# A two-layer graph network on one core: the first MLP layer cut into seven pieces and placed between the last block products

## The chip, the core and the metric

One core of one Trainium2 chip runs the whole network in one launch. The metric is the device time of the launch in microseconds (us); lower is better. TensorE is called PE below, VectorE DVE, ScalarE ACT, GpSimd POOL and SyncE SP, as in the profile. Lines such as L1056 are lines of the kernel before.

## The reference

There are 3125 nodes with 128 features and 53125 edges sorted by destination. Two residual layers follow each other, each with a layer norm:

```python
# layer 0: relational convolution with 32 edge types and 8 bases
msg  = sum_b((x[src] @ weight[b]) * w_comp[etype][:, b]) * norm
x1   = layernorm(x + relu(segment_sum(msg, dst) + bias))
# layer 1: graph isomorphism layer with an MLP
neigh = segment_sum(x1[src] + edge_attr, dst)
h   = ((1 + eps) * x1 + neigh) @ W1 + b1                  # 128 -> 256
h   = relu((h - mean(h, 0)) * rsqrt(var(h, 0) + 1e-5) * gamma + beta)   # batch norm over the nodes
out = layernorm(x1 + h @ W2 + b2)
```

## The kernel before

Nodes lie along the free axis in 128-partition tables. `sums[:, B]` is the table of the layer-1 aggregate, 128 features by 3125 nodes; `x1_t` holds x1 with features on partitions. Six chunks of 512 nodes and a rest of 53 make up the node axis (`CHUNKS` is 6).

Most of the time goes into a long stage over the edges, which makes the sums of layer 0 and counts of neighbours (an adjacency table in DRAM), and finishes layer 0 chunk by chunk. What the change touches is the end.

**Final blocks.** The edges are cut into 13 blocks. The neighbour sum of a block is a chain of products of x1 (three bf16 parts) with the block's counts: `final_products(n)` on PE, through `block_products` (L1056), 15 matmuls of 264 columns for each of the last 13 entries of `FINALS`, one for each block, after seven shorter "fills" of 12 matmuls for blocks that lagged. DVE adds each result from its PSUM bank into a sliding window of `sums[:, B]` in `add_block` (L1466): two adds for a block, each at an offset that is loaded from a table into registers first (L1454). The order on PE and on DVE is the order of `FINALS`. A bank is used again once the add that emptied it is done; six banks rotate (`FINAL_BANKS`). After the third of the 13 blocks DVE also adds the bias b2 to the whole of `x1_t` (`bias_x1`, L1563).

**First MLP layer.** When all adds are done (`round_done[1]`), PE multiplies W1 with `sums[:, B]`, chunk by chunk (`into_hidden`, L1186: two f32 products for a chunk, into banks 0 and 1 or 2 and 3 in turn). ACT adds b1 and copies each product to `hidden` in SBUF (`keep_hidden`, L892). DVE takes the batch-norm statistics of each (`hidden_stats`, L1646). All three run as loops over the chunks. A pair of banks is filled again when ACT has copied it.

**After it.** DVE joins the statistics (`bn_aggr`, L1652), a short chain of small operations on DVE and ACT gives scale and shift, ACT applies them with a ReLU (`relu_hidden`, L903), and PE multiplies with W2 (`into_out`, L1205) into seven output banks into which `x1_into_out` (L1197) has put x1 by products with the identity. Before: five chunks of `x1_into_out` follow the first layer at once, the last two come after the first chunk of `into_out`. Then DVE and ACT take the second layer norm (L1665, L1668, L1682) and SP stores.

A flag, worked out on DVE at the start, sends the program to a slower path (the `Else` of every engine's `If(wide < 1)`) when the edges don't have the expected shape. The code of the first MLP layer stands behind that `If`, shared by both paths.

Of the kernel before, what the change touches and what calls it, by code (L numbers as in the profile page):

```python
# [5 lines left out]
F32 = mybir.dt.float32  # L6
# [3 lines left out]
ALU = mybir.AluOpType  # L10
# [5 lines left out]
P = 128  # L16
# [18 lines left out]
def gnn_resnorm_kernel(nc, x, src, dst, edge_attr, etype, norm, weight, w_comp, bias0,  # L35
# [117 lines left out]
    FINAL_BANKS = (7, 3, 4, 6, 5, 1)  # L153
# [19 lines left out]
    with ExitStack() as ctx:  # L173
# [48 lines left out]
        ranges = (U - 1, U - 1, U, U, LOOPED, 8, PAIRS)  # L222
# [114 lines left out]
        hidden = sums[:, 0:2, 0:N]  # L337
# [408 lines left out]
        def _(act):  # L746
# [79 lines left out]

            places = [None] * GU
            with act.If(wide < 1):
# [24 lines left out]
                for k, n in LATE_CHUNKS:  # L853
                    keep_x1_columns(k, n)

# [25 lines left out]
            with act.If(wide > 0):  # L881
                wide_slots(0)
                act.wait_ge(round_done[0], 1)
                act.wait_ge(weights_in, 16 * 12)
                chunk_pipeline(act, relu_agg, deviations(0), keep_x1)
                wide_slots(1)
            act.wait_ge(weights_in, 16 * 12)

            def keep_hidden(k, s, n):
                act.wait_ge(hidden_mm, k + 1)  # L890
                for j in range(2):
                    nc.scalar.activation(hidden[:, j, span(k, n)], psum[:, 2 * s + j, 0:n], ACT.Identity,  # L892
                                         bias=b1_col[:, j:j + 1]).then_inc(hidden_ready, 1)

            chunk_pipeline(act, keep_hidden)
# [4 lines left out]
            def relu_hidden(k, n):  # L900
                for j in range(2):
                    units = hidden[:, j, k * CHUNK:k * CHUNK + n]
# [20 lines left out]
        def _(pe):  # L923
# [62 lines left out]
            wide = read_flag(pe, ENGINE.PE)  # L986

            def narrow_sums():
# [110 lines left out]
                def final_products(n):  # L1099
                    b, first, last = FINALS[n]  # L1100
                    bank = FINAL_BANKS[n % len(FINAL_BANKS)]
# [3 lines left out]
                    if n >= len(FINAL_BANKS):  # L1105
                        pe.wait_ge(nbr_added, BLOCK * (NRUNS + n + 1 - len(FINAL_BANKS)))
# [5 lines left out]
                    block_products(bank, tiles)  # L1112

# [9 lines left out]
                for n in range(len(FILLS), len(FINALS)):  # L1123
                    final_products(n)
# [50 lines left out]
            with pe.Else():  # L1175
# [4 lines left out]
                wide_round(1)  # L1180
            pe.wait_ge(weights_in, 16 * 12)

            def into_hidden(k, s, n):
                pe.wait_ge(hidden_ready, k * 2 + 2)
                for j in range(2):
                    last = nc.tensor.matmul(psum[:, 2 * s + j, 0:n], w1_sb[:, j * P:(j + 1) * P],  # L1186
                                            sums[:, B, span(k, n)], start=True, stop=True)
                last.then_inc(hidden_mm, 1)

            pe.wait_ge(round_done[1], 1)  # L1190
            chunk_pipeline(pe, into_hidden)
            def x1_into_out(k, n):
                if OUT_BANKS[k] < 4:
                    pe.wait_ge(hidden_ready, 18 if OUT_BANKS[k] < 2 else 16)
                for i, rows in tiles_of(n):
                    first = k * CHUNK + i * P
                    nc.tensor.matmul(psum[0:rows, OUT_BANKS[k], i * P:(i + 1) * P], x1_t[:, first:first + rows],  # L1197
                                     ident[:, :], start=(i == 0), stop=False)

            def into_out(k, n):  # L1200
                for j in range(2):
                    pe.wait_ge(relu_ready, 2 * k + j + 1)
                    for i, rows in tiles_of(n):
                        first = k * CHUNK + i * P
                        product = nc.tensor.matmul(psum[0:rows, OUT_BANKS[k], i * P:(i + 1) * P],  # L1205
                                                   hidden[:, j, first:first + rows], w2_sb[:, j, :],
# [3 lines left out]
            pe.wait_ge(x1_biased, 1)  # L1210
# [9 lines left out]
        def _(dve):  # L1220
# [96 lines left out]
            for k in range(2):  # L1317
# [22 lines left out]
                                           unit_row[:, 0:U:PU], ALU.add, ALU.subtract)  # L1340
# [376 lines left out]
```

## Time and profile before

| | us |
|---|---|
| median of 3 runs | 667.16 |
| lowest, highest | 665.38, 667.47 |
| profiled execution, its own time | 668.43 |
| its span, first to last instruction | 666.6 |

The mean granted clock of PE over the span is 0.87 of full speed. The share of busy time in the span is 81% for PE, 74% for DVE and 44% for ACT, but these are means over stages that differ; the change concerns the last 65 us.

### The profile page before, as it was taken

To read this page: it belongs to the slowest core of one execution; us is meant where nothing else is said; L and a number is where in the kernel's file an instruction comes from. 1 tells how busy PE (TensorE), PEld (TensorE's weight loads), DVE (VectorE), ACT (ScalarE), POOL (GpSimd) and SP (SyncE) were. 2 spreads that over 40 slices of the span, in tenths; PEclk is the share of its full clock that TensorE was granted. 3 is DMA by queue.
4 is the path that set the end of the run, shared out by engine and by line. 5 is a ranking of instruction groups with operands and counts; after the bars stand their busy time and mean duration, and the time that the engine had idled before them with its cause. 6 is when DMAs were issued, how large, how long until landed. Compare 5 with 4: busy or idle time off the path is not lost.

```text
span 666.6 us, 13302 instructions
## 1 busy us (share of the span) xinstructions
PE 538.1 (81%) x3971; PEld 452.7 (68%) x3971; DVE 496.4 (74%) x1866; ACT 294.7 (44%) x672; POOL 415.0 (62%) x434
## 2 busy tenths in 40 slices
PE   4777776898768597778787678798679999999893
PEld 3466766868668376666566566677569789868573
DVE  6999878878978768888757878858886476545456
ACT  9736555656663455545434444445531000000274
POOL 6777777777777777777757566657657777200000
PEclk9979767686788788687899598898779999999998
DMA  5414566655556546568556367746658675670003
GB/s 126 117 53 116 161 175 189 195 158 167 169 170 185 163 139 182 156 185 259 157 146 216 105 188 212 221 145 205 206 151 272 224 243 152 214 267 2 2 1 97
DMA packets 97035, 108.21 MB, mean 162 GB/s; under 512 B 10805, under 2 KB 81446, under 8 KB 96962
## 3 DMA queue, kind: packets, MB, share of 16 engines
q1 hardware_dynamic: 80898, 79.25, 39.3%
q0 software_dynamic: 13312, 27.29, 14.2%
q10 hardware_dynamic: 2752, 0.79, 0.5%
q8 instruction: 34, 0.56, 0.4%
q14 instruction: 39, 0.32, 0.1%
HBM read 81.73 MB, written 25.56 MB: 161 GB/s over the span
## 4 chain that ended last, share of the span: by engine, by line
PE 39%; DVE 32%; issue 8%; DMA 7%; ACT 6%; DVEq 5%; SPq 1%; ACTq 0%
PE psum L1056 13%; PE psum L1002 9%; DVE etype_hot L1391 7%; DMA adjacency<-adj_flat 7%; PE psum L1008 6%; PE psum L1032 5%; DVE etype_hot L1388 5%; DVE sums_flat L1512 5%; PE psum L1023 4%; DVE adj_flat L1482 3%; DVE weighted L1310 3%; ACT adj_flat L781 2%; ACT adj_flat L807 2%; DVE adj_flat L1286 2%; DVEq L1485 1%
## 5 line engine op out<-in xcount | busy, mean ns | idle before, releaser
L717 POOL DMA_INDIRECT gathered_flat<-in_x_dram,src_i x416 | 412.7, 992 | 155.7 <-issue 92.1
L1002 PE MATMUL psum<-weighted,gathered_flat 128*128 128x160 f32 (+1 forms) x832 | 162.1, 325 | 7.2 <-issue 4.9
L781 ACT ACTIVATE adj_flat<-zero_col 128x450 f16<-128x450 f32 x208 | 108.9, 582 | 125.8 <-DMA adjacency<-adj_flat 115.3
L1002 PEld LDWEIGHTS psum<-weighted,gathered_flat 128*128 128x128 f32 x832 | 144.4, 223 | 18.9 <-issue 17.1
L1023 PE MATMUL psum<-etype_hot 128*128 128x300 f16 (+2 forms) x624 | 110.3, 299 | 50.4 <-DVE etype_hot L1391 25.4
L1512 DVE TENSOR_TENSOR sums_flat<-psum,sums_flat 128x180 f32 x208 | 71.6, 344 | 89.5 <-PE psum L1008 57.6
L1391 DVE TENSOR_SCALAR etype_hot<-iota_key,key_t 128x300 f16<-128x300 f16 (+1 forms) x416 | 136.1, 330 | 0.0
L1008 PEld LDWEIGHTS psum<-hot,attrs 128*128 128x128 f32 x832 | 127.2, 219 | 0.0
L1008 PE MATMUL psum<-hot,attrs 128*128 128x20 f32 (+1 forms) x832 | 122.8, 264 | 0.0
L1023 PEld LDWEIGHTS psum<-etype_hot 128*128 128x128 f16 x624 | 67.8, 130 | 66.1 <-DVE etype_hot L1391 36.5
L807 ACT ACTIVATE adj_flat<-psum 128x475 f32 x182 | 107.5, 591 | 0.2 <-issue 0.2
L1388 DVE TENSOR_SCALAR etype_hot<-iota_key,gathered_flat 128x128 f16<-128x128 f16 x416 | 102.1, 245 | 0.1
L805 ACT ACTIVATE gathered_flat<-psum 128x25 f16<-128x25 f32 x182 | 34.8, 191 | 107.8 <-PE psum L1023 73.5
L1056 PE MATMUL psum<-sums_flat 128*128 128x264 f16 x570 | 74.7, 290 | 8.9 <-DVE sums_flat L1466 8.8
L1310 DVE TENSOR_TENSOR weighted<-hot,coef 128x640 f32<-128x640 f32 x104 | 72.5, 738 | 1.8
L1056 PEld LDWEIGHTS psum<-sums_flat 128*128 128x128 bf16 x570 | 57.6, 103 | 23.5 <-issue 12.4
L1482 DVE TENSOR_TENSOR adj_flat<-gathered_flat,adj_flat 128x25 f16 x182 | 47.7, 265 | 22.7 <-DVE adj_flat L1482 18.7
L1056 PE MATMUL psum<-coef,sums_flat 128*128 128x264 f16 x330 | 48.7, 306 | 8.1 <-DVE sums_flat L1466 8.0
L1466 DVE TENSOR_TENSOR sums_flat<-psum,sums_flat 128x132 f32 x130 | 38.1, 293 | 22.4 <-DVE sums_flat L1466 6.5
L1032 PE MATMUL psum<-sums_flat,gathered_flat 128*128 128x512 f32 (+1 forms) x112 | 50.7, 587 | 5.0 <-DVE sums_flat L1466 5.0
L1056 PEld LDWEIGHTS psum<-coef,sums_flat 128*128 128x128 bf16 x330 | 35.0, 109 | 17.9 <-issue 10.1
L1032 PEld LDWEIGHTS psum<-sums_flat,gathered_flat 128*128 128x128 f32 x112 | 19.7, 202 | 20.1 <-issue 20.0
(144 smaller groups left out, 342.3 us busy)
## 6 DMA issues: line engine op xcount, KB each, us to landing
attrs<-in_edge_attr_dram SPq DMA_DIRECT2D x51, 512.0 KB
adjacency<-adj_flat SPq DMA_DIRECT2D x26, 900.0 KB, 5.0
sums_flat<-adjacency SPq DMA_DIRECT2D x13, 576.0 KB, 8.2
gathered_flat<-in_x_dram,src_i POOLq DMA_INDIRECT x416
coef<-adjacency SPq DMA_DIRECT2D x23, 288.0 KB, 7.0
sums_flat<-adjacency SPq DMA_DIRECT2D x5, 648.0 KB, 8.5
sums_flat<-adjacency SPq DMA_DIRECT2D x9, 288.0 KB, 7.3
out_dram<-gathered_flat SPq DMA_DIRECT2D x6, 256.0 KB
```

The costliest lines, as they stand in the source:

```text
L717: pool.indirect_dma_start(gathered[:, t % (RING * GROUP), :], None, x[:, :], bass.IndirectOffsetOnAxis(src_i[:, t:t + 1], 0)).then_inc(gat ...
L781: piece = nc.scalar.activation(adj_ring[:, s, j * size:(j + 1) * size], zero_col[:, 0:1].to_broadcast([P, size]), ACT.Copy)
L807: nc.scalar.activation(target[:, :, bass.ds(places[u % GU] + 1, WIN - 1)], counts[:, :, 1:WIN], ACT.Copy).then_inc(counts_copied, 1)
L1002: nc.tensor.matmul(ps[:, 0:B, STARTS[i]:STARTS[i] + WIDTHS[i]], gathered[:, (u * UNIT + i) % (RING * GROUP), 0:F], weighted_tiles(s, i)[:, ...
L1008: last = nc.tensor.matmul(ps[:, B, STARTS[i]:STARTS[i] + WIDTHS[i]], attrs[:, s * GROUP + j, :], hot_tiles(s, i)[:, u % GU, :], start=(i = ...
L1023: last = nc.tensor.matmul(adj_counts(u)[:, :, lo:hi], low_hot[:, u % KEYRING, i, :], source[:, :, lo - STARTS[i]:hi - STARTS[i]], start=(i ...
L1032: product = nc.tensor.matmul(bank, w_base[:, b, :], sums[:, b, k * CHUNK:k * CHUNK + n], start=(b == 0), stop=(b == B - 1))
L1056: product = nc.tensor.matmul(psum[:, bank, 0:BLOCK * SPAN], x1_part(k, c)[:, i * F:(i + 1) * F], counts[:, :, 0:SPAN], start=(h == tiles[0 ...
L1310: last = nc.vector.tensor_tensor(weighted_tiles(s % 2, i), hot_tiles(s % 2, i).unsqueeze(2).to_broadcast([P, HALF, B, n]), coef[:, g * GRO ...
L1388: nc.vector.tensor_scalar(low_hot[:, u % KEYRING, i, :], iota_key[:, 0:P], low_t[:, t:t + 1], None, ALU.is_equal)
L1391: last = nc.vector.tensor_scalar(key_hot[:, u % KEYRING, i, 0:n], iota_key[:, 0:n], key_t[:, t:t + 1], None, ALU.is_equal)
L1512: nc.vector.tensor_tensor(window, unit_psum(u), window, ALU.add).then_inc(added, 1)
```

## The change

The first layer moves into the narrow path and is cut into seven pieces of nodes: 0 to 512, 512 to 1024, 1024 to 1536, 1536 to 2048, 2048 to 2560, 2560 to 2816, 2816 to 3125. Piece k may start when the adds through block `COVERED[k]` (2, 4, 6, 8, 10, 11, 12) are done, since later blocks don't touch its nodes; two new entries in the flag's table test that.

- PE: after the products of blocks 3, 5, 7, 9 and 11 come pieces 0 to 4; after those of block 12 comes piece 5, then one chunk of `x1_into_out`, then piece 6, then the six other chunks of `x1_into_out`.
- ACT: the copies of the seven pieces follow the copies of x1, without a loop. The second half of `hidden` moves to the SBUF of the adjacency ring.
- DVE: the statistics of pieces 0 to 3 follow the adds of blocks 4, 6, 8 and 10; those of pieces 4 and 5 follow the add of block 11; then come the add of block 12 and the statistics of piece 6.
- The 13 blocks use bank 3 once and then 4, 6, 5 and 7 in turn; a product waits for the add of the last earlier user of its bank.

```diff
-    FINAL_BANKS = (7, 3, 4, 6, 5, 1)
+    FINAL_BANKS = [(7, 3, 4, 6, 5, 1)[n % 6] for n in range(len(FILLS))] + [3] + [(4, 6, 5, 7)[b % 4] for b in range(BLOCKS - 1)]
+    PIECE_AT = [k * CHUNK for k in range(CHUNKS)] + [(CHUNKS - 1) * CHUNK + CHUNK // 2, N]
+    PIECES = len(PIECE_AT) - 1
+    COVERED = [2 * k + 2 for k in range(CHUNKS - 1)] + [BLOCKS - 2, BLOCKS - 1]
...
-        hidden = sums[:, 0:2, 0:N]
+        hidden_rows = (sums[:, 0, 0:N], adj_flat.bitcast(F32)[:, 0:N])
...
+                act.wait_ge(weights_in, 16 * 12)
+                for i in range(2):
+                    act.wait_ge(adj_out[i], 16 * BLOCKS)
+                for k in range(PIECES):
+                    keep_hidden(*piece(k))
...
+                def piece_into_hidden(k):
+                    pe.wait_ge(nbr_added, BLOCK * (NRUNS + len(FILLS) + COVERED[k] + 1))
+                    pe.wait_ge(own_added, CHUNKS + 1)
+                    pe.wait_ge(x1_kept, CHUNKS + 1)
+                    into_hidden(*piece(k))
...
-                for n in range(len(FILLS), len(FINALS)):
-                    final_products(n)
+                for b in range(BLOCKS - 1):
+                    final_products(len(FILLS) + b)
+                    for k in range(CHUNKS - 1):
+                        if b == COVERED[k] + 1:
+                            piece_into_hidden(k)
+                final_products(len(FILLS) + BLOCKS - 1)
+                piece_into_hidden(PIECES - 2)
+                pe.wait_ge(x1_biased, 1)
+                x1_into_out(1, CHUNK)
+                piece_into_hidden(PIECES - 1)
+                for k, n in ALL_CHUNKS:
+                    if k != 1:
+                        x1_into_out(k, n)
...
-            pe.wait_ge(round_done[1], 1)
-            chunk_pipeline(pe, into_hidden)
...
-            for k, n in ALL_CHUNKS[0:CHUNKS - 1]:
-                x1_into_out(k, n)
             for k, n in ALL_CHUNKS:
-                if k == 1:
-                    for late in LATE_CHUNKS:
-                        x1_into_out(*late)
                 into_out(k, n)
...
+            nc.vector.scalar_tensor_tensor(
+                excess[7], iota_win[0:1, 1:CHUNKS], float(CHUNK),
+                unit_row[:, span_units * (COVERED[0] + 1):span_units * (COVERED[CHUNKS - 2] + 1) + 1:2 * span_units],
+                ALU.mult, ALU.subtract)
+            nc.vector.tensor_scalar(excess[8], unit_row[:, span_units * (BLOCKS - 1):span_units * (BLOCKS - 1) + 1], -1.0,
+                                    float(PIECE_AT[PIECES - 1]), ALU.mult, ALU.add)
...
-                    add_block(NRUNS + n, FINAL_BANKS[n % len(FINAL_BANKS)], block_bases(b))
+                    add_block(NRUNS + n, FINAL_BANKS[n], block_bases(b))
                     if n == len(FILLS) + 2:
                         bias_x1()
+                    for k in range(CHUNKS - 1):
+                        if n >= len(FILLS) and b == min(COVERED[k] + 2, BLOCKS - 2):
+                            hidden_stats(*piece(k))
+                    if n >= len(FILLS) and b == BLOCKS - 2:
+                        hidden_stats(*piece(PIECES - 2))
+                hidden_stats(*piece(PIECES - 1))
                 dve.wait_ge(nbr_added, BLOCK * (NRUNS + len(FINALS)))
...
-            chunk_pipeline(dve, hidden_stats)
```

## Rows read from the trace of the kernel before

**Rows 1.** Chain that ended last, 602 us on: start us, us, what.
```profile
602.01 22.04 PE psum L1056 x195
...
625.46 1.97 PE psum L1186 x4
...
640.60 0.56 DVE bn_mv L1652 x2
...
643.17 2.05 PE psum L1205 x16
645.22 1.25 PE psum L1197 x10
```

**Rows 2.** Timeline of DVE: start us, us, instruction, count [idle before <-releaser].
```profile
611.40 0.74 DVE L1466 TENSOR_TENSOR sums_flat<-psum,sums_flat 128x132 f32 x2 [0.46 <-DVE sums_flat L1466]
612.05 1.84 DVE L1563 TENSOR_SCALAR sums_flat<-sums_flat,b_col 128x3125 f32<-128x3125 f32 x1
613.80 0.73 DVE L1466 TENSOR_TENSOR sums_flat<-psum,sums_flat 128x132 f32 x2
...
624.56 0.73 DVE L1466 TENSOR_TENSOR sums_flat<-psum,sums_flat 128x132 f32 x2 [0.46 <-DVE sums_flat L1466]
...
648.49 0.89 DVE L1665 BATCH_NORM_STATS2 ln_part<-psum 128x6 f32<-128x128 f32 x4 [1.92 <-PE psum L1205]
```

**Rows 3.** Line L1454 from 598 to 640 us: durations in ns, min/median/max.
```profile
L1454 DVEq TENSOR_LOAD <-base_row x20: 507/510/514, 598.3 to 623.8; - x20
```

**Rows 4.** Timeline of all engines inside the first MLP layer.
```profile
631.59 0.19 PEld L1186 LDWEIGHTS psum<-sums_flat,gathered_flat 128*128 128x128 f32 x1 [0.24 <-issue]
...
632.31 1.26 ACT L892 ACTIVATE sums_flat<-psum,b_col 128x512 f32 x2 [1.10 <-PE psum L1186]
...
633.76 1.29 DVE L1646 BATCH_NORM_STATS2 bn_part<-sums_flat  x2 [1.21 <-ACT sums_flat L892]
...
637.70 4.69 PE L1197 MATMUL psum<-ident,sums_flat 128*128 128x128 f32 x40
```

**Rows 5.** Lines L892 and L1646: durations in ns, min/median/max, all widths.
```profile
L892 ACT ACTIVATE sums_flat<-psum,b_col x14: 308/684/697, 628.8 to 639.0; 128x512 f32 x8, 128x512 f32<-128x512 f32 x4, 128x53 f32<-128x53 f32 x2
...
L1646 DVE BATCH_NORM_STATS2 bn_part<-sums_flat x14: 198/677/696, 630.1 to 640.4; - x8, 128x6 f32<-128x512 f32 x4, 128x6 f32<-128x53 f32 x2
```

**Rows 6.** Timeline of PE after four of its idles.
```profile
42.29 1.07 PE L1002 MATMUL psum<-weighted,gathered_flat 128*128 128x160 f32 x3 [2.31 <-DVE weighted L1310]
...
399.19 1.06 PE L1056 MATMUL psum<-coef,sums_flat 128*128 128x264 f16 x8 [1.87 <-DVE sums_flat L1466]
...
410.23 4.53 PE L1056 MATMUL psum<-sums_flat 128*128 128x264 f16 x24 [1.18 <-DVE sums_flat L1466]
...
488.39 0.82 PE L1056 MATMUL psum<-sums_flat 128*128 128x264 f16 x3 [3.76 <-DVE sums_flat L1466]
```

**Rows 7.** Busy time by stretch, after these idles and a late one; PEclk third from the end.
```profile
42.30:49.00 6.70, 5.90 (x28) 5.55 (x28) 6.52 (x28) 3.28 (x8) 5.18 (x6) 0.50 0.18 50
399.30:402.70 3.40, 3.40 (x32) 3.19 (x31) 2.03 (x9) 1.27 (x4) 2.54 (x3) 1.00 0.69 225
410.90:414.20 3.30, 3.30 (x17) 2.26 (x15) 2.63 (x12) 1.18 (x3) 0.84 (x1) 0.50 0.57 182
...
488.40:491.80 3.40, 3.40 (x16) 2.36 (x17) 3.00 (x11) 0.68 (x2) 1.21 (x2) 0.50 0.16 42
...
625.50:628.90 3.40, 3.40 (x8) 1.36 (x8) 0.00 (x0) 1.40 (x2) 0.00 (x0) 1.00 0.01 2
```

**Rows 8.** DVE's branch over the slow path, and instruction fetches from 626 to 627 us.
```profile
L1631 DVEq COMPARE_BRANCH  x2: 55/56/57, 44.0 to 625.4; - x2
...
GB/s 0 0 0 0 0 0 0 0 0 0 0 0 0 0 0 0 0 0 0 0 0 0 0 0 0 328 0 0 0 0 0 0 0 0 0 0 0 0 0 0
...
q14 instruction: 1, 0.01, 2.1%
```

**Rows 9.** Chain that ended last, in the setup at 17 us.
```profile
17.39 0.08 DVE coef L1336
```

More of the change, by code:

```diff
@@ L825, in keep_x1_columns, with keep_hidden @@
                                      ACT.Copy).then_inc(x1_kept, 1)
+            def keep_hidden(k, s, n, place=None):
+                act.wait_ge(hidden_mm, k + 1)
+                for j in range(2):
+                    nc.scalar.activation(hidden_rows[j][:, place or span(k, n)], psum[:, 2 * s + j, 0:n], ACT.Identity,
+                                         bias=b1_col[:, j:j + 1]).then_inc(hidden_ready, 1)
             places = [None] * GU
@@ L886, in _ @@
                 wide_slots(1)
+                chunk_pipeline(act, keep_hidden)
             act.wait_ge(weights_in, 16 * 12)
[L889 to L895, printed above, removed]
             act.wait_ge(bn_var, 2)
@@ L986, in _, with into_hidden, x1_into_out @@
             wide = read_flag(pe, ENGINE.PE)
+            def into_hidden(k, s, n, place=None):
+                pe.wait_ge(hidden_ready, k * 2 + 2)
+                for j in range(2):
+                    last = nc.tensor.matmul(psum[:, 2 * s + j, 0:n], w1_sb[:, j * P:(j + 1) * P],
+                                            sums[:, B, place or span(k, n)], start=True, stop=True)
+                last.then_inc(hidden_mm, 1)
+            def x1_into_out(k, n):
+                if OUT_BANKS[k] < 4:
+                    pe.wait_ge(hidden_ready, 18 if OUT_BANKS[k] < 2 else 16)
+                for i, rows in tiles_of(n):
+                    first = k * CHUNK + i * P
+                    nc.tensor.matmul(psum[0:rows, OUT_BANKS[k], i * P:(i + 1) * P], x1_t[:, first:first + rows],
+                                     ident[:, :], start=(i == 0), stop=False)
             def narrow_sums():
@@ L1180, in _ @@
                 wide_round(1)
-            pe.wait_ge(weights_in, 16 * 12)
[L1183 to L1188, printed above, removed]
-            pe.wait_ge(round_done[1], 1)
-            chunk_pipeline(pe, into_hidden)
[L1192 to L1198, printed above, removed]
+                pe.wait_ge(round_done[1], 1)
+                chunk_pipeline(pe, into_hidden)
+                pe.wait_ge(x1_biased, 1)
+                for k, n in ALL_CHUNKS:
+                    x1_into_out(k, n)
+            pe.wait_ge(weights_in, 16 * 12)
             def into_out(k, n):
@@ L1467, in add_block, with hidden_stats @@
                                             ALU.add).then_inc(nbr_added, 1)
+            def hidden_stats(k, s, n, place=None):
+                dve.wait_ge(hidden_ready, k * 2 + 6)
+                for j in range(2):
+                    nc.vector.bn_stats(bn_part[:, j, bass.ds(k, 1), :].rearrange("p a c -> p (a c)"),
+                                       hidden_rows[j][:, place or span(k, n)]).then_inc(bn_step, 1)
             def narrow_sums():
@@ L1641, in _ @@
                 wide_round(1)
-            def hidden_stats(k, s, n):
-                dve.wait_ge(hidden_ready, k * 2 + 6)
-                for j in range(2):
-                    nc.vector.bn_stats(bn_part[:, j, bass.ds(k, 1), :].rearrange("p a c -> p (a c)"),
-                                       hidden[:, j, span(k, n)]).then_inc(bn_step, 1)
-            chunk_pipeline(dve, hidden_stats)
+                chunk_pipeline(dve, hidden_stats)
             dve.wait_ge(bn_step, 2 * (CHUNKS + 1))
```

20 lines of the change are left out of this document (13 added, 7 removed).

## The prediction

> **What bounds the kernel now.** I read the chain that ended last first, from 602 us on, because the change touches nothing earlier but one setup step. The first of the 13 last blocks starts on PE at 602.01 and their 195 products take 22.04 us without a break: 1.695 us a block, or 0.113 us a product [rows 1]. The first layer starts at 625.46, so PE stood still for only 1.41 us in between, waiting for the last add on DVE, which starts at 624.56 and runs 0.73 us [rows 1, 2]. The statistics are joined from 640.60 on, the product with W2 starts at 643.17, its second chunk at 645.22 + 1.25 = 646.47 because two late chunks of x1 stand between, and DVE, idle for 1.92 us, gets that second chunk at 648.49 [rows 1, 2]. From there the end follows at a fixed distance, since DVE then has little idle time of its own. So the measure of the change is when the second chunk of the W2 product can start: 646.47 now.
>
> What the reader is to see is that PE, not the order of the stages, is the scarce engine here. From 602.01 to 643.17 it has 22.04 us of block products, 10.5 of the first layer (6.1 chunks at the 1.72 worked out below) and 4.69 of x1 (the row comes below) to do in 41.16 us: some 3.9 us of idle in all. Putting the first layer between the blocks can win back only these; and it can make new idles, because DVE runs behind. From block 3's adds at 613.80 to block 12's at 624.56 it takes 10.76 / 9 = 1.195 us a block, 0.73 of adds and 0.46 of idle [rows 2], the idle being the rest of a load of two offsets, 0.51 us [rows 3]. The add of block 2 runs from 611.40 to 612.14 [rows 2], while PE has finished block 3 at 602.01 + 4 x 1.695 = 608.79.
>
> **The first piece.** Piece 0 stands behind block 3 on PE and waits for the add of block 2. Nothing ahead of that add is moved by the change, on DVE or PE. So PE idles from 608.79 to 612.14 + 0.13 = 612.27 (from the end of DVE's last add, 625.29, to PE's first product after it, 625.46, it is 0.17, with one more semaphore between): 3.48 us. Everything on PE is queued behind it: block 4 and all that follows. The wait for the x1 copies, and for the own sums, is at that time long satisfied (DVE has already gone past the own sums to reach block 2), and costs nothing.
>
> **From the first piece to piece 5.** A piece of 512 columns is two f32 products of two passes each, and the passes come 0.19 + 0.24 = 0.43 us apart [rows 4]: 1.72 us; in proportion 0.86 for 256 columns and 1.04 for 309. From 612.27 PE has nine blocks (15.26), five pieces (8.60) and piece 5 (0.86) before it, 24.72 us, if nothing holds it up, and ends at 636.99. Does DVE hold it up? Its work for two blocks is 2 x 0.73, one load in the open (0.46) and 1.29 for a pair of statistics [rows 4], 3.2 us. The second load hides under the statistics, as the one after the bias does: the add at 613.80 has no idle before it [rows 2]. PE needs 2 x 1.695 + 1.72 = 5.11 us for the same two blocks. So DVE catches up within two pieces and waits for PE from then on. ACT needs 1.26 us a piece [rows 4]; its table load falls into the first piece, where DVE still works on block 4. Four banks in place of six for the blocks cost nothing: a block waits for the add of four blocks before, one that DVE has always done by then.
>
> **The tail.** Behind piece 5 all is in series, since the add of block 12 stands behind the statistics of piece 5 on DVE, and piece 6 waits for that add. From the end of a piece's time on PE to ACT I take 0.30 us (the first chunk's group runs 1.97 us, not 1.72 [rows 1], and a semaphore follows), from ACT to DVE 0.1 (633.76 against 633.57 [rows 4], with a loop's steps in it). ACT copies piece 5 from 637.29. A single copy is 684 ns at 512 columns and 308 at 53, a single statistic 677 and 198 [rows 5], so 0.82 and 1.04 ns a column; a pair at 256 columns takes 1.26 - 0.42 = 0.84 and 1.29 - 0.53 = 0.76 us, at 309 columns 0.93 and 0.87. ACT ends at 638.13, DVE's statistics at 638.99, the add of block 12, its load hidden, at 639.80. PE does one chunk of `x1_into_out` meanwhile (40 passes take 4.69 us [rows 4], 0.117 each, so 0.94) and is idle from 637.93 to 639.94. Piece 6 ends at 640.98, its copies at 642.21, its statistics at 643.18. The join starts at 643.2, 2.6 us later than before.
>
> **After the join.** From the join to the first W2 product it was 643.17 - 640.60 = 2.57 us [rows 1], so 645.77. On PE 42 passes of x1 follow piece 6, 640.98 + 4.92 = 645.90, so the first W2 chunk starts there and the second, 2.05 us later [rows 1], at 647.95. Before it was 646.47: the two late chunks of x1 no longer stand between, which gives 1.25 back. Net +1.5 us, at full clock and with free branches.
>
> **PE's clock.** After an idle of 2.31 us PE's granted clock was 0.50 (1.2 in place of 2.4 GHz) for the next 6.7 us, after 3.76 us it was 0.50, after 1.87 us once 1.00, and after 1.18 us once 0.50 [rows 6, 7]. The new idle is 3.48 us, and on its far side PE is the bound. The cost of one fall is seen at 410.23: 24 block products took 4.53 us [rows 6], where 24 x 0.113 and a last pass's drain would be 2.9. That is 1.6 to 1.7 us lost. A fall twice as long, as after 42.29, would lose 3.3; none, 0. I take 1.7: the new idle lies between those of 2.31 and 3.76 us that were both followed by a fall, and the fall at 410.9 is the nearest row, as the same block products run in it [rows 6, 7].
>
> **The branch.** In the changed kernel DVE leaves the narrow path, and jumps over the slow one, between the statistics of piece 6 and the join. Before, it jumped at 625.4, and its next work had to wait for ACT's copies anyway. An instruction fetch shows at 626.65 and takes 2.1% of 16 engines' us, 0.34 us [rows 8]: 1.6 us from branch to code, if it belongs to the branch. DVE issues the branch when the second statistic starts, at 643.18 - 0.47 = 642.7, so the join would start at 644.3 to 644.4, the first W2 chunk at 646.97 and the second at 649.02. The cost is 1.05 us, or 0 if the code is already there. I take 1.05, as the fetch comes so soon behind the branch. The Trainium skill (Runtime: NRT & Kernel Launch, Instruction fetch mechanics) says that a taken branch to code outside the small window held on the engine stalls until a fetch brings it; by it the sum has +2.55 here, without it +1.5. No row shows DVE waiting for such a fetch. PE jumps too, behind its last x1 product: that costs nothing where the W2 product waits for the ReLU, 1.07 us after 645.90, and without this cover up to those 1.6 us. ACT jumps at 642.2 and is not needed before the join is done.
>
> **Setup.** The flag's table gets two small DVE operations. One like them shows 0.08 us on the chain [rows 9], which runs through DVE there: 0.2 us for both and the longer scan, at most 0.3.
>
> **Sum.** +1.5 + 1.05 + 1.7 + 0.2 = +4.45 us. On the profiled execution's own 668.43 (span 666.6) that is 672.9; it ran 1.3 above the median of 667.16, and on the median it is 671.6.
>
> **Rivals.**
> 1. *The first idle doesn't lower the clock, and the branch is free.* For it: after the idle of 1.41 us late in the kernel the clock stayed at 1.00, and after one of 1.87 us as well [rows 6, 7]. Against it: two longer ones shown did. Then +1.7, 668.9. Chance 0.20.
> 2. *A second fall, after the idle before piece 6.* It is 2.0 us, between the 1.87 that lowered nothing and the 2.31 that did. It would stretch the 42 passes of x1 by 1.7; as the branch has already put the W2 product 1.05 behind them, 0.65 of it shows, and up to 1.7 if piece 6 is slowed too: 672.3 to 673.3. Chance 0.24.
> 3. *The other side: the adds are not late at the first piece.* If the add of block 2 were done by 608.8, the idle of 3.48 us and the fall after it would both be gone, and with a free branch the sum is 1.7 - 3.5 = -1.8, or 665.4, and beyond 2.0 if the idle before piece 6 shrinks too. It decides from the point where block 2 is added 3.3 us earlier than in the trace. Against it: that add, the fills' adds ahead of it and their loads are untouched. Chance 0.05.
>
> **How the numbers follow.** My forecast, one fall with or without the branch's stall, has 0.48; its own range is 670.2 to 672.6. The 0.03 left is for mixtures. 0.3% is 2.0 us, about what a measurement of this kernel can tell from no change. Rival 1 lies just inside it and gives nearly all of "same", 0.19; rival 3 gives faster, 0.05; the forecast and rival 2 give slower, 0.76. The range reaches from a little below rival 1 to beyond rival 2, with part of a longer fall: 668.3 to 674.2.
>
> **What would show it.** In the changed profile: an idle of about 3.4 us on PE at the first L1186-like product, released by DVE's add; a granted clock of 0.50 after it, and block products 0.2 us apart there; PE without idle from then to piece 5; DVE waiting for PE at every second block; an idle of 2 us before piece 6; the join some 5 to 6 us later than 640.6 on the old scale; a gap between DVE's last statistic and the join above 1 us; and no x1 product between the first two W2 chunks. The prediction is wrong if PE's first wait is short, if the clock stays at 1.00, or if DVE rather than PE sets the pace after the first piece.

## The result, and the profile after

| | before | after |
|---|---|---|
| median, us | 667.13 (665.03 to 669.26, 10 runs) | 674.57 (670.15 to 678.06, 10 runs) |
| ratio, 95% interval | 1 | 1.0106 [1.0078, 1.0135] |
| profiled execution, its own time / span | 668.43 / 666.6 | 675.56 / 673.8 |

The changed kernel is 1.1% slower: 7.4 us, where 4.45 had been forecast; 674.57 lies just outside the range that ended at 674.2. All ratios of this document leave out executions more than 1.5% above the fastest of their kernel (two of e16's twelve, one each of e7's and e15's), while the medians are of all.

Stages ahead of the change end at another time in every execution, so the end is measured here from a fixed mark: the start on PE of the last chain of the fills (12 products, which no edit touches) to the end of DVE's last operation. Two rows for each kernel give it, before first, from the timelines of PE and DVE (start us, us, instruction, count, idle before and its releaser); the row between them is the first W2 product.

```profile
599.87 1.51 PE L1056 MATMUL psum<-sums_flat 128*128 128x264 f16 x12 [0.99 <-DVE sums_flat L1466]
...
643.17 1.05 PE L1205 MATMUL psum<-gathered_flat,sums_flat 128*128 128x128 f32 x7 [0.78 <-ACT sums_flat L903]
...
661.53 0.40 DVE L1682 TENSOR_SCALAR gathered_flat<-psum,ln_mv,ln_rstd 53x128 f32<-53x128 f32 x1
```

The same of the kernel after, with what lies between: the adds and the first piece (compare [rows 2]), the idle before piece 6, the join and the first W2 product.

```profile
598.14 1.51 PE L1087 MATMUL psum<-sums_flat 128*128 128x264 f16 x12 [0.99 <-DVE sums_flat L1503]
...
609.67 0.73 DVE L1503 TENSOR_TENSOR sums_flat<-psum,sums_flat 128x132 f32 x2 [0.46 <-DVE sums_flat L1503]
610.47 3.65 PE L1007 MATMUL psum<-sums_flat,gathered_flat 128*128 128x512 f32 x4 [3.33 <-DVE sums_flat L1503]
...
621.07 0.73 DVE L1503 TENSOR_TENSOR sums_flat<-psum,sums_flat 128x132 f32 x2 [2.53 <-PE psum L1087]
...
639.51 1.31 PE L1007 MATMUL psum<-sums_flat,gathered_flat 128*128 128x309 f32 x4 [1.55 <-DVE sums_flat L1503]
...
642.21 0.47 DVE L1509 BATCH_NORM_STATS2 bn_part<-adj_flat 128x6 f32<-128x309 f32 x1
644.83 0.55 DVE L1695 BATCH_NORM_AGGREGATE bn_mv<-bn_part 128x2 f32<-128x42 f32 x2 [2.16 <-issue]
645.46 1.28 ACT L913 ACT_TABLE_LOAD   x1 [3.68 <-DVE bn_mv L1695]
646.75 0.30 ACT L913 ACTIVATE bn_std<-bn_mv,ln_eps_col 128x2 f32<-128x2 f32 x1
...
648.83 2.04 PE L1241 MATMUL psum<-gathered_flat,sums_flat 128*128 128x128 f32 x8 [3.19 <-ACT sums_flat L919]
...
655.62 0.89 DVE L1708 BATCH_NORM_STATS2 ln_part<-psum 128x6 f32<-128x128 f32 x4 [1.70 <-PE psum L1241]
...
668.65 0.40 DVE L1725 TENSOR_SCALAR gathered_flat<-psum,ln_mv,ln_rstd 53x128 f32<-53x128 f32 x1
```

From the mark to the end it was 661.93 - 599.87 = 62.06 us before and is 669.05 - 598.14 = 70.91 now: +8.85. The mark itself came 1.73 us earlier in this execution, and 668.43 + 8.85 - 1.73 = 675.55 is within 0.01 of its own time. The first W2 product starts 43.30 us after the mark before and 50.69 now.

What the chain of waits shows of the new order, from the first piece on (start us, us, what): PE without a break from piece 0 to piece 5, then the series, then a hole of 2.15 us that nothing explains but issue, then ACT's table load as a link of its own.

```profile
610.47 3.65 PE psum L1007 x4
614.11 3.41 PE psum L1087 x30
617.52 1.72 PE psum L1007 x4
...
636.20 0.88 PE psum L1007 x4
637.10 0.47 ACT sums_flat L841
...
642.69 2.15 issue
644.83 0.56 DVE bn_mv L1695 x2
645.46 1.28 ACT L913
...
648.83 6.77 PE psum L1241 x32
```

Before, the join followed the last statistic at once (640.60 behind one that ended at 640.56), and ACT had its table by then:

```profile
639.29 1.28 ACT L897 ACT_TABLE_LOAD   x1
640.60 0.55 DVE L1652 BATCH_NORM_AGGREGATE bn_mv<-bn_part 128x2 f32<-128x42 f32 x2
641.19 0.30 ACT L897 ACTIVATE bn_std<-bn_mv,ln_eps_col 128x2 f32<-128x2 f32 x1 [0.62 <-DVE bn_mv L1652]
```

Busy time by stretch of the kernel after (PEclk third from the end, as in [rows 7]). The clock fell twice: at the first piece, and at the first two W2 chunks. It did not fall behind the idle before piece 6.

```profile
611.00:614.40 3.40, 3.40 (x8) 1.25 (x7) 1.66 (x3) 0.17 (x1) 0.00 (x0) 0.55 0.00 0
...
640.00:643.40 3.40, 3.40 (x29) 3.19 (x28) 0.86 (x2) 0.93 (x2) 0.00 (x0) 1.00 0.01 2
648.20:651.60 3.40, 2.77 (x13) 2.80 (x14) 0.00 (x0) 3.40 (x6) 0.00 (x0) 0.50 0.00 0
651.60:655.00 3.40, 3.40 (x18) 3.40 (x18) 1.27 (x8) 1.65 (x4) 0.00 (x0) 0.50 0.00 0
655.10:658.50 3.40, 3.40 (x33) 3.40 (x32) 2.81 (x14) 2.10 (x4) 0.00 (x0) 1.00 0.01 2
```

### The profile page after: what moved, and what is told of

Same layout as the page of the kernel before. It is cut to its first block, busy times and chain, and to the rows that moved or that the text cites. A ratio compares the mean times of both kernels' runs of the same rounds, so it can differ in the third digit from the quotient of the medians.

```text
span 673.8 us, 13272 instructions
## 1 busy us (share of the span) xinstructions
PE 538.8 (80%) x3971; PEld 452.3 (67%) x3971; DVE 495.1 (73%) x1868; ACT 293.5 (44%) x671; POOL 414.5 (62%) x434
## 4 chain that ended last, share of the span: by engine, by line
DVE 39%; PE 35%; issue 8%; DMA 6%; DVEq 6%; ACT 4%; SPq 1%; ACTq 0%
PE psum L1087 11%; DVE etype_hot L1428 9%; PE psum L1033 7%; DVE etype_hot L1425 6%; PE psum L1063 6%; DVE sums_flat L1555 6%; DMA adjacency<-adj_flat 5%; PE psum L1039 4%; DVE adj_flat L1525 4%; DVE weighted L1340 3%; PE psum L1054 3%; PE psum L1007 2%; DVE adj_flat L1316 2%; DVEq L1528 2%; DVE sums_flat L1503 2%
## 5 line engine op out<-in xcount | busy, mean ns | idle before, releaser
L1039 PEld LDWEIGHTS psum<-hot,attrs 128*128 128x128 f32 x832 | 125.2, 216 | 0.0
L1039 PE MATMUL psum<-hot,attrs 128*128 128x20 f32 (+1 forms) x832 | 121.1, 262 | 0.0
L1054 PEld LDWEIGHTS psum<-etype_hot 128*128 128x128 f16 x624 | 66.0, 127 | 75.8 <-DVE etype_hot L1428 38.8
```

The source lines that it names most:

```text
L1039: last = nc.tensor.matmul(ps[:, B, STARTS[i]:STARTS[i] + WIDTHS[i]], attrs[:, s * GROUP + j, :], hot_tiles(s, i)[:, u % GU, :], start=(i = ...
L1054: last = nc.tensor.matmul(adj_counts(u)[:, :, lo:hi], low_hot[:, u % KEYRING, i, :], source[:, :, lo - STARTS[i]:hi - STARTS[i]], start=(i ...
```

## The experiments

Theory after the result: three costs stand between the forecast and the measurement, all behind the last statistic: DVE's branch over the slow path (more than forecast), ACT's table load behind its wait (not forecast), and a second fall of PE's clock in the idle that these two lengthen. Rivals: the first idle and its fall cost more than they show, or the adding of the pieces between the blocks is itself the loss. "To W2" and "to the end" are distances from the mark, one profile each; the ratio is to the kernel before on the same chip, from 5 to 12 executions (it is not the quotient of the two medians and differs from it by up to 0.2%).

| kernel | median us | ratio, 95% | to W2 | to the end |
|---|---|---|---|---|
| before | 667.13 | | 43.30 | 62.06 |
| after | 674.57 | 1.0106 [1.0078, 1.0135] | 50.69 | 70.91 |
| e1 join ahead of DVE's branch | 671.02 | 1.0065 [1.0032, 1.0098] | 48.68 | 65.96 |
| e2 table loaded early | 673.26 | 1.0096 [1.0065, 1.0126] | 49.08 | 67.99 |
| e3 first idle filled | 673.11 | 1.0104 [1.0051, 1.0157] | 49.08 | 68.00 |
| e4 pieces two blocks later | 670.01 | 1.0045 [1.0011, 1.0080] | 46.71 | 66.88 |
| e5 = e1 + e2 | 671.69 | 1.0077 [1.0049, 1.0106] | 49.24 | 68.14 |
| e6 idle before W2 filled | 672.93 | 1.0081 [1.0054, 1.0107] | 52.15 | 71.06 |
| e7 = e4 + e5 + add first | 666.01 | 0.9999 [0.9968, 1.0029] | 43.07 | 60.35 |
| e8 = e4 + add first | 666.43 | 1.0006 [0.9977, 1.0036] | 44.30 | 61.58 |
| e9 = e7, no branch of PE | 663.45 | 0.9945 [0.9913, 0.9977] | 41.83 | 59.15 |
| e10 = e5, no branch of PE | 669.66 | 1.0032 [1.0009, 1.0055] | 48.71 | 66.03 |
| e11 = e13 + idle before W2 filled | 676.15 | 1.0112 [1.0079, 1.0145] | 50.51 | 67.82 |
| e12 = e9 with a fifth bank | 666.31 | 0.9975 [0.9946, 1.0005] | 41.36 | 58.68 |
| e13 no branch of PE | 677.16 | 1.0152 [1.0122, 1.0181] | 50.28 | 70.42 |
| e14 = e13 + idle filled, 18 products | 672.52 | 1.0068 [1.0042, 1.0093] | 50.51 | 67.82 |
| e15 = e10 + e3 | 667.54 | 0.9997 [0.9969, 1.0024] | 45.91 | 63.22 |
| e16 = e9 again | 664.28 | 0.9941 [0.9910, 0.9972] | 41.83 | 59.14 |

The mark lies between 593.6 and 604.0 us in these profiles, and the shift of a median differs from the shift of its distance by up to 3.1 us (e11 and e12 by +3.1 and +2.4, e6 by -2.8). A single cost is therefore read from the distances, and the medians and ratios say whether a kernel as a whole is faster. The same kernel gave the same distances twice (e9 and e16, to 0.01 us). What a distance does hold is the size of the first fall, which differs between kernels: from piece 0 to piece 1 it is 6.64 to 6.90 us in eight of them, and 8.18 in e10.

**e1: the join inside both paths, ahead of DVE's branch.**

```diff
                 narrow_sums()
                 dve.sem_inc(round_done[1], 1)
+                join_stats()
...
                 chunk_pipeline(dve, hidden_stats)
+                join_stats()
-            dve.wait_ge(bn_step, 2 * (CHUNKS + 1))
...
-            nc.vector.tensor_tensor(bn_shift[:, :], beta_col[:, :], bn_ms[:, :], ALU.subtract).then_inc(bn_ready, 1)
```

> DVE's join of the statistics and the small operations behind it stand in the narrow path, so that DVE's branch over the slow path comes after them. Theory (the 2.16 us between DVE's last statistic and the join are the branch and its instruction fetch): that gap falls below 0.1 us and the join starts 2.1 us earlier against the last statistic. ACT still has its own branch and its table load behind the wait for the join, so the W2 product gains 1.4 to 2.1 us; the time is 672 to 673, and 669 to 670 where the fall of PE's clock in the W2 product goes as well. Rival (the gap is a wait of the join for its statistics, or DVE's own drain): the gap stays at 2.16 us and the time at 674.6.

```profile
642.58 0.47 DVE L1509 BATCH_NORM_STATS2 bn_part<-adj_flat 128x6 f32<-128x309 f32 x1
643.08 0.55 DVE L1683 BATCH_NORM_AGGREGATE bn_mv<-bn_part 128x2 f32<-128x42 f32 x2
643.70 1.28 ACT L913 ACT_TABLE_LOAD   x1 [1.55 <-DVE bn_mv L1683]
...
647.18 1.13 PE L1241 MATMUL psum<-gathered_flat,sums_flat 128*128 128x128 f32 x8 [1.18 <-ACT sums_flat L919]
```

The hole is gone: the join starts 0.03 us behind the last statistic. W2 starts 2.0 us earlier, PE's idle ahead of it shrinks from 3.19 to 1.18 us, and its first eight products take 1.13 us in place of 2.04: no second fall. The end comes 4.95 us sooner, 2.0 for the branch and the rest for the fall. The median came down by 3.6, a little less than was expected for the case that the fall goes too.

**e2: a root on a spare column ahead of ACT's wait, so that the table is loaded there.**

```diff
+            nc.scalar.activation(spare_std[:, :], ln_eps_col[:, 0:1], ACT.Sqrt)
             act.wait_ge(bn_var, 2)
```

> One more square root on a spare column, on ACT right behind its branch and ahead of the wait for the join, so that the table load comes before that wait. Theory (the load of 1.28 us, hidden under the statistics before, is now on the path): the root starts within 0.3 us of the join's end in place of 1.37, and the W2 product 1.1 to 1.3 us earlier: 673.4, or 670.5 where the clock fall goes too. Rival (the load would be hidden anyway because ACT's own instruction fetch is what is late): the root starts no earlier, 674.6.

```profile
639.90 1.28 ACT L913 ACT_TABLE_LOAD   x1
642.87 0.55 DVE L1697 BATCH_NORM_AGGREGATE bn_mv<-bn_part 128x2 f32<-128x42 f32 x2 [2.09 <-issue]
643.45 0.29 ACT L915 ACTIVATE bn_std<-bn_mv,ln_eps_col 128x2 f32<-128x2 f32 x1 [2.05 <-DVE bn_mv L1697]
...
645.52 1.68 PE L1243 MATMUL psum<-gathered_flat,sums_flat 128*128 128x128 f32 x8 [1.79 <-ACT sums_flat L921]
```

The load goes ahead of the join, and the root follows the join by 0.03 us. From the join to W2 it takes 2.65 us in place of 4.00. W2 starts 1.6 us earlier, 0.2 of it from a shorter first fall. The median moved by 1.3 us, too little for medians to tell here; the distance to the end fell by 2.9, as the second fall became shorter too.

**e3: 28 products into a free bank behind block 3, where PE waits for the add.**

```diff
+                    if k == 0:
+                        for _ in range(28):
+                            nc.tensor.matmul(psum[:, 2, 0:2 * SPAN], x1_part(0, 0)[:, 0:F], x1_part(0, 1)[:, 0:2 * SPAN],
+                                             start=True, stop=True)
                     pe.wait_ge(nbr_added, BLOCK * (NRUNS + len(FILLS) + COVERED[k] + 1))
```

> 28 further products of 264 columns into a bank that is free fill PE's first idle of 3.3 us, ahead of the wait of piece 0; nothing else changes, so the wait itself stays. Theory (the idle lowers the clock, and the fall costs 1.7 us): granted clock 1.00 after it, piece 0 takes 1.72 us and not 3.4, piece 0 starts when it did, and the time is 672.9. Rival (the clock falls because of the f32 products, or the fall costs nothing as DVE sets the pace): the clock is 0.50 there all the same, or the time stays at 674.6.

```profile
607.45 3.31 PE L1150 MATMUL psum<-sums_flat 128*128 128x264 bf16 x28
610.94 1.98 PE L1007 MATMUL psum<-sums_flat,gathered_flat 128*128 128x512 f32 x4 [0.18 <-DVE sums_flat L1507]
```

With no idle there was no fall: piece 0 takes 1.98 us in place of 3.65. W2 comes 1.6 us sooner. The idle's 3.33 us themselves stay, since the add comes no earlier. The end comes 2.9 sooner, as the second fall was shorter here too. The median is what was expected, but the ratio, 1.0104, can't be told from the 1.0106 of the kernel after.

**e4: pieces 0 to 3 two blocks later, and piece 4 behind block 12.**

```diff
-                        if b == COVERED[k] + 1:
+                        if b == COVERED[k] + 3:
                             piece_into_hidden(k)
                 final_products(len(FILLS) + BLOCKS - 1)
+                piece_into_hidden(CHUNKS - 2)
...
-                        if n >= len(FILLS) and b == min(COVERED[k] + 2, BLOCKS - 2):
+                        if n >= len(FILLS) and b == min(COVERED[k] + 4, BLOCKS - 2):
```

> Pieces 0 to 4 each come two blocks later on PE, and their statistics two blocks later on DVE; the tail's order stays. Theory (the piece stands too early for DVE's lag): no idle and no fall at the first piece, PE without a break until piece 5, and the W2 product 5 us earlier against the first block: 669.5. Rival (DVE's adds and statistics are the bound in this stage, so the wait only moves): PE waits for adds at later pieces instead, and the time stays within 1 us of 674.6.

The first idle and its fall are gone. In their place stand 0.54 us ahead of block 5, which needs a bank that is still being added, and 2.21 us (1.55 in the kernel after) before piece 6. W2 starts 4.0 us earlier, where 5 had been expected; the second fall (idle 3.15 us, clock 0.50) is still there.

**e5: e1 and e2 together.**

> Both repairs behind the last piece together: DVE's join ahead of its branch, and ACT's early root. Theory (branch 2.1 us and table load 1.3 us in series make PE's idle of 3.2 us, and that idle makes the second fall of the clock, 2.7 us): the W2 product follows the x1 products with under 0.5 us of idle, the clock stays at 1.00 there, and the gain is 2.1 + 1.3 + 2.7 less what the x1 products then hide, some 5.5 to 6: 668.7. Rival (the fall comes from what PE runs there, not from the idle): the clock falls all the same and the gain is 3.2: 671.4.

This missed: 671.69, and at the end 2.2 us behind e1 in the distances. The time is the rival's, but not its reason, as e10 will show. The ReLU of the first chunk's first half was done at 647.05, but W2 started only at 649.20, 1.74 us behind the last x1 product:

```profile
649.20 1.05 PE L1243 MATMUL psum<-gathered_flat,sums_flat 128*128 128x128 f32 x7 [1.74 <-ACT adj_flat L921]
```

The releaser named had been done at 647.76, so it is something else: PE's own branch, uncovered now that ACT is early (e10 tries it). An idle of this length and the fall behind it gave back what the table had won.

**e6: 26 products into a free bank behind the last x1 product, ahead of PE's branch.**

> 26 further products of 264 columns into a free bank behind the last x1 product fill PE's idle before the W2 product; branch and table load stay. Theory (the second fall follows from the idle alone and costs 2.7 us): the W2 product starts when it did against the first block, at a clock of 1.00, its first two chunks take 4.1 us in place of 6.8, and the time is 671.9. Rival (the W2 product is bound by ACT's ReLU there): the time stays at 674.6 although the clock doesn't fall.

This missed, and tells nothing of the fall: the products moved PE's branch back, W2 stood 1.85 us behind the last of them, though the ReLU was done about 2 us ahead, and the clock fell all the same.

**e7 and e8: the late pieces of e4, with the add of block 12 ahead of the statistics of pieces 3 to 6** (so that piece 6 follows piece 5 on PE at once); e7 also has e1 and e2.

```diff
-                    if n >= len(FILLS) and b == BLOCKS - 2:
-                        hidden_stats(*piece(PIECES - 2))
-                hidden_stats(*piece(PIECES - 1))
+                for k in range(PIECES - 4, PIECES):
+                    hidden_stats(*piece(k))
...
-                x1_into_out(1, CHUNK)
                 piece_into_hidden(PIECES - 1)
+                pe.wait_ge(x1_biased, 1)
```

> Four edits together: pieces 0 to 4 two blocks later, the add of block 12 on DVE ahead of the statistics of pieces 3 to 6 (so that piece 6 follows piece 5 at once), the join ahead of DVE's branch, and the early root. Theory (PE is the bound of this stage, and each idle of PE is what the change lost): PE is busy from the first block to the W2 product but for 0.5 us, the W2 product's second chunk starts 3.5 to 4 us earlier than in the kernel before, measured from the first block: 663 to 664 where the kernel before has 667. Rival (DVE and ACT, with 14 more statistics and copies behind the last blocks, set the end): the last piece's statistics end late, and the time is 666 or more.

> Pieces later and the add of block 12 first, without the two repairs behind the last piece. Theory: PE has no idle of a us until its last x1 product; then the branch and the table load leave it idle for about 3 us, the clock falls, and the time is 667 to 669, about that of the kernel before; the difference to the run with all four edits, 4 to 5 us, is what branch, table load and second fall cost. Rival (those two are hidden once the x1 products all stand behind the last piece): within 1 us of the run with all four.

e7 came out level with the kernel before, where 663 to 664 had been expected; PE's branch again stood between the x1 products and W2 (idle 1.16 us, the ReLU long done). e8 holds a surprise. Its join still stands 2.25 us behind the last statistic and the table load is on the path, and PE's idle ahead of W2 is 2.40 us, yet the clock did not fall:

```profile
642.79 1.13 PE L1240 MATMUL psum<-gathered_flat,sums_flat 128*128 128x128 f32 x8 [2.40 <-ACT sums_flat L919]
```

So its expectation missed: 4 to 5 us above e7 were expected, and it lies 0.4 above by the medians and 1.2 by the distances, near the rival. With no fall, and with all of x1 behind piece 6, branch and table load add only 1.24 us to the idle that PE's branch leaves in e7.

**e9 and e10: PE's W2 products inside both paths, so that PE has no branch ahead of W2;** e9 on e7, e10 on e5.

```diff
             with pe.If(wide < 1):
                 narrow_sums()
+                for k, n in ALL_CHUNKS:
+                    into_out(k, n)
...
-            for k, n in ALL_CHUNKS:
-                into_out(k, n)
```

> The run with four edits, and PE's W2 products moved into both paths, so that PE's own branch comes after the last of them. Theory (PE's branch, 1.2 to 1.8 us from the last x1 product to the first W2 product, is what was left on the path): the W2 product follows the last x1 product without an idle, 1.1 us earlier than in the run with four edits, and the time is 664.5 to 665 against a kernel before at 667. Rival (that idle is the wait for ACT's ReLU): the idle stays at 1.16 us and the time at 666.

> The changed kernel with join, early root and PE's W2 products all ahead of the branches, its pieces as they were. Theory (in the run with join and early root PE's own branch made an idle of 1.74 us and with it the second fall): no idle before the W2 product, no fall of the clock there, 3.1 us less than that run, and what is left against the kernel before is the first piece's idle, its fall and the tail: 668.6 to 670. Rival (the W2 product is late for another reason): 671.7 as in that run.

e10 was met; e9 came out 1 us below what was expected, with W2 1.24 us earlier than in e7, where 1.1 was expected. In e10 the first W2 product follows x1 without idle (the first two rows, against 1.74 us in e5), and all three missed terms are out: 1.0032 in place of 1.0106. By the distances e10 is no better than e1 (66.03 and 65.96), since its first fall was 1.3 us longer. In e9 (the last two rows) W2 follows as closely, and the clock stays at 1.00 from the fills to W2.

```profile
642.71 4.98 PE L1018 MATMUL psum<-ident,sums_flat 128*128 128x128 f32 x42
...
647.62 1.16 PE L1228 MATMUL psum<-gathered_flat,sums_flat 128*128 128x128 f32 x8
```

```profile
635.29 5.87 PE L1018 MATMUL psum<-ident,sums_flat 128*128 128x128 f32 x50
...
641.10 1.16 PE L1227 MATMUL psum<-gathered_flat,sums_flat 128*128 128x128 f32 x8
```

**e11, e13 and e14: what the second fall costs.** e13 is the changed kernel with W2 inside the paths alone; e11 and e14 add 26 and 18 products behind the last x1 product.

> The changed kernel with 26 products of 264 columns into a free bank behind the last x1 product, and PE's W2 products ahead of PE's branch, so that the filling doesn't push the branch back as it did the first time. DVE's branch and ACT's table load stay. Theory (the second fall follows from PE's idle and costs 2.7 us): the W2 product starts at the same distance from the first block as in the changed kernel, 50.7 us from the product chain of 12 that ends the fills, at a clock of 1.00, and the time is 671.9. Rival (the fall has another cause or costs nothing): the clock falls all the same, or the time stays at 674.6.

> The changed kernel with PE's W2 products inside both paths of the flag, so that PE has no branch between the x1 products and W2. Theory (PE's branch lies beside the longer chain over DVE's branch, the join and the table load): no change, 674.5 us (673 to 676), W2 still released by the ReLU after an idle of some 3 us, and the clock still falls there. Rival (PE's branch is on the path as well): 1 to 1.5 us less, 673.

> As e13, with 18 products of 264 columns into a free bank behind the last x1 product, to be compared with e13. They end some 2 us later, about 1 us ahead of the ReLU. Theory (PE's idle ahead of W2 lowers the clock, and the fall costs the first W2 chunks some 3 us): no fall, the first W2 chunks at 0.9 us each, the distance from the last chain of the fills to the last W2 product 3 us shorter than in e13, the time 671.5 us. Rival (the fall costs nothing, as the medians of e11 would have it): the distance and the time as in e13.

The first rows are of e13, the second of e14.

```profile
647.55 2.07 PE L1226 MATMUL psum<-gathered_flat,sums_flat 128*128 128x128 f32 x8 [3.04 <-ACT sums_flat L919]
```

```profile
651.41 2.20 PE L1234 MATMUL psum<-sums_flat 128*128 128x264 bf16 x18
...
654.49 1.16 PE L1226 MATMUL psum<-gathered_flat,sums_flat 128*128 128x128 f32 x8 [0.88 <-ACT sums_flat L919]
```

With W2 at the same distance (50.28 and 50.51), from W2 to the end it is 70.42 - 50.28 = 20.14 us with the fall and 67.82 - 50.51 = 17.31 without: the fall costs 2.83. e11, with no idle at all ahead of W2, gives the same 17.31. The medians agree in sign (e14 is 4.6 below e13). e13's own median is 2.6 above that of the kernel after and outside the 673 to 676 expected, unexplained; its distances and its idle are as expected. e11 missed its time although its distances equal those of e14: its mark came at 602.24, 4.1 us later than in the kernel after, and no edit of it reaches the stages ahead. Why the mark moves stays open.

**e12, e15 and e16.** e12 gives block 4 a free bank, so that block 5 finds one (the idle of 0.54 us); e15 is e10 with the 28 products of e3; e16 is e9 again.

```diff
-[3] + [(4, 6, 5, 7)[b % 4] for b in range(BLOCKS - 1)]
+[3, 4, 6, 5, 2] + [(7, 4, 6, 5)[b % 4] for b in range(BLOCKS - 5)]
```

> The run with five edits, and one more bank (2) in the blocks' rotation, so that block 5 needn't wait for the add of block 1. Theory: PE's idle of 0.54 us at block 5 goes and nothing takes its place: 0.5 us less than the run with five edits, 664. Rival (DVE's lag then shows at the next piece or block): no difference.

> e10 (join ahead of the branch, table loaded early, W2 inside the paths) with the 28 products of e3 in the first idle: 669.7 of e10 less one fall of the clock in the block products, 1.7 us: 668.0 us (667 to 669), which would leave the first idle itself and the series behind piece 5 as what keeps the kernel above the one before. Rival (the time won is lost again in the series at the end): 669.5.

> e9 once more, the same kernel: 663.5 us, 0.9945 of the kernel before, if its gain belongs to the kernel; 665 to 667 if the spread of the earlier stages made it.

e12 won its 0.47 us in the distance, while its median is 2.9 above e9's: the mark again, and no gain shown. e15 takes the first fall out of e10: 2.1 us by the medians and 2.8 by the distance (the fall of e10 was a long one: 8.18 us from piece 0 to piece 1, against 5.20 in e15). It is level with the kernel before, though it still has the idle of some 3.5 us that it only fills. e16 repeats e9: 664.28, 0.9941.

## Why the prediction missed: point by point

**Held.** The first idle was 3.33 us (forecast 3.48), released by DVE's add, and the clock fell at its end. From piece 0 to piece 1 it is 617.36 - 610.47 = 6.89 us; in e3, without the fall, 616.14 - 610.94 = 5.20, so the fall cost 1.7, as forecast. That size is partly luck: it was taken from block products, while here nearly all of it lay on piece 0, and in e10 the same idle cost 2.98. PE then ran without idle to piece 5, and DVE waited for it 2.53 us at every second block. The wait for the x1 copies cost nothing: DVE's add released the first piece. The idle before piece 6 was 1.55 (forecast 2.0), and the last statistic ended at 642.68, 44.54 us behind the mark; the forecast, fall included, was 643.18 + 1.7 - 599.87 = 45.01. The early x1 chunks gave what was said: in e14 it takes 17.31 us from W2 to the end, by the forecast 2.05 + (661.93 - 646.47) = 17.51, before 18.76. Rival 1 is out. Rival 3 asked for the add of block 2 to be done when PE gets there, and it was not; e4 shows what lies in it: with the pieces later there is no such idle.

**Failed: the step "The branch".** The hole in front of the join is 2.15 us where the sum had 644.40 - 643.18 = 1.22. The size came from a fetch in the trace before, whose end was taken for the start of the code: 1.6 us from branch to code. In the kernel after the branch was issued at 642.3, just behind the start of the last statistic, as forecast, and the join started 2.5 us behind it. A fetch stands in the hole too, at 642.98 (3.2% of 16 engines' us, 0.51 us), but nothing shows that it is the branch's: e1 has one at the same 44.84 us from the mark, at 643.34, although its branch comes only at 645.9. The first two rows are of the kernel after, the others of e1.

```profile
L1680 DVEq COMPARE_BRANCH  x2: 55/56/57, 43.9 to 642.3; - x2
```

```profile
q14 instruction: 1, 0.01, 3.2%
```

```profile
L1691 DVEq COMPARE_BRANCH  x2: 55/56/57, 44.0 to 645.9; - x2
```

```profile
q14 instruction: 1, 0.01, 3.1%
```

A second fetch in the hole, at 644.33, is missing in e13, where the hole stands. So that the branch makes the hole is shown by e1; that it waits for a fetch, and why it is 2 us long, stays open. The hole was 2.07 to 2.25 us in the nine kernels with the branch ahead of the join (after, e2, e3, e4, e6, e8, e11, e13, e14), and absent where the join stands ahead of the branch (e1, e5, e7, e9, e10, e12, e15, e16). The rule of the Trainium skill that the prediction weighed (Runtime: NRT & Kernel Launch, Instruction fetch mechanics: a taken branch out of the fetched window stalls until its code is fetched) agrees with these as far as the stall goes; the fetch they don't show.

**Failed in the same step: "ACT jumps at 642.2 and is not needed before the join is done".** ACT's jump cost nothing (e2 loads the table at 639.90, right behind the copies). But the table load of the root, which before stood at 639.29 beside the last statistics, now stands behind the wait for the join. From the join to W2 it takes 4.00 us, not the 2.57 that was taken over: 1.28 of the 1.43 is the load (e2 takes out 1.35 of it). The load that the prediction placed at the first piece isn't there: ACT's copies start at 614.23 without one. The Trainium skill (ScalarE activation tables: per-element evaluation and per-set limits, Table sets in the compiler and the runtime) says that loads are placed block by block. The trace agrees in so far as the load at 645.46 stands there although ACT's last load, at 170.5, was for the same function and none lies between. Here the loop with the copies in front of the root was taken away; that this is what moved the load behind the wait was not tried.

**Failed: the place of the second fall.** Rival 2 had it behind the idle before piece 6, with 0.65 to 1.7 us. There the clock stayed at 1.00 (640.00 to 643.40). It fell instead behind the idle ahead of W2, which the sum had at 646.97 - 645.90 = 1.07 us: the two misses above, 0.93 and 1.43, made 3.19 of it. e14 shows that the fall came of this idle: with most of it filled and W2 at the same distance there is no fall, and the price is 2.83 (e13 against e14). e1 takes out the first miss, and the idle of 1.18 us that is left brings no fall. e8 shows that such an idle need not bring one: 2.40 us there did not.

The sum then closes. To W2 the forecast was 646.97 + 1.7 - 599.87 = 48.80, measured 50.69: -0.47 at the last statistic, +0.93 for the branch, +1.43 for the table load and its neighbours. From W2 to the end the forecast was 17.51, measured 20.22: +2.71, the second fall, which the sum had at nothing. Together +4.60 on a forecast of +4.25 in this stage: 8.85. The 0.2 us of the setup can't be told from the 1.73 by which the mark came earlier. Of the rivals after the result, the first idle is worth what it shows, and the pieces between the blocks are no loss in themselves: e9 keeps them and beats the kernel before twice, by about 0.5% (medians 3.8 and 3.0 us lower).

## What to carry to other kernels

When work moves into one arm of a branch, look at what each engine does first behind the join of the arms: its jump, its table load and its first wait may now stand in the open, and durations copied from the trace of before need not hold. Late microseconds on a small serial chain can cost twice if they leave TensorE idle just ahead of a product. Put a piece as far behind the add that it needs as the adder is behind, two blocks here, and let the last add go ahead of statistics that nobody waits for.

## What the runs showed of the hardware

- A taken branch of DVE cost 2.07 to 2.25 us of idle ahead of the join; one of PE left W2 1.74 us behind x1 in e5, where e10 without it shows no idle. ACT's showed none: in e2 its table load starts 0.02 us behind its last copy.
- Length alone did not settle whether an idle of PE lowers its clock. It fell behind idles of 1.74, 1.79, 1.85, 3.04, 3.11 (e3, there only after the first eight products), 3.15, 3.19 and 3.33 us, and stayed at full speed behind 0.88, 1.16, 1.18, 1.55, 1.76 (e3, before piece 6), 2.21 (e4, before piece 6) and 2.40 (e8). What else decides was not tried.
- The first fall cost 1.7 us in the kernel after, 1.4 to 1.7 in seven others and 8.18 - 5.20 = 2.98 in e10, at the same place and behind the same idle. From W2 to the end it took 17.28 to 17.32 us without the second fall, 18.90 to 18.92 with it in e2, e3, e5 and e6, and 20.14 to 20.22 in e4, e13 and the kernel after.
